# Bias matmuls over 64 partitions instead of 128 in an attention and expert kernel

## The chip, the cores and the metric

The kernel runs on one core of a Trainium2 chip. The metric is the device time of one execution in microseconds (us); lower is better. Three runs of the kernel before gave 611.53, 612.73 and 612.14 us, median 612.14.

## The reference

Two layers act on x, of shape (2, 2048, 128). The first is Performer attention with a feed-forward part, the second a shared expert plus the best two of eight experts. The change touches the attention's feature maps alone:

```python
def _phi(u, omega):
    proj = jnp.einsum('bhsk,mk->bhsm', u, omega)
    sq = 0.5 * jnp.sum(u * u, axis=-1, keepdims=True)
    stab = jnp.max(proj, axis=-1, keepdims=True)
    m = jnp.asarray(M, u.dtype)
    return jnp.exp(proj - sq - stab) / jnp.sqrt(m) + 1e-06
...
pq = _phi(q * scale, omega)
pk = _phi(k * scale, omega)
kv = jnp.einsum('bhsm,bhsk->bhmk', pk, v)
z = jnp.sum(pk, axis=2)
num = jnp.einsum('bhsm,bhmk->bhsk', pq, kv)
den = jnp.einsum('bhsm,bhm->bhs', pq, z)
out = num / den[..., None]
```

There are 16 heads of 8 elements and 32 features for each head, so 512 feature columns.

## The kernel before

For each of the two batches (b) TensorE first runs a loop over 16 tiles of 128 tokens (i), in four groups of 512 tokens (g). Per tile it makes q, k, v (pQKV, three float32r matmuls of 384 columns, lines 616 to 618, hi and lo parts), the raw k features (pPK, three matmuls of 512 columns) and the raw q features (pPQ, three more). VectorE takes maxima over the features of each head and sums of squares, adds them to one number per token and head, for q and for k, and splits each into a hi and a lo part (CHL). The bias that every feature needs, sq + stab, is thus held in 4 x 16 = 64 columns: q hi, q lo, k hi, k lo. CHL has 128 columns, of which the upper 64 are set to zero once (line 1152). TensorE turns CHL (line 667) so that these columns become partitions, and ScalarE copies the turned block to CT (line 935).

The bias is then spread over the 512 features by a matmul. For k, line 676 (`bias_k`) adds CT (the loaded weights) times selK (streamed, 512 columns) to pPK, and ScalarE's Exp (line 939) makes PK of it. For q, `features_q` computes the features of a whole group again, transposed, in four chunks c: three matmuls (lines 616 to 618) and line 705, selQ (the loaded weights) times CT (streamed, 512 columns), all into one bank pF; Exp (line 946) makes PQT. selQ and selK hold 1, 0 or -1 and are zero in the rows that they don't pick. They are built once by GpSimd: four affine_selects (line 460), two sums (lines 470 and 471), and two casts on VectorE (lines 1156 and 1157).

`sum_kv` (lines 685 and 690) accumulates k times v and the sum of k in four column blocks of 32: each of its 16 matmuls on line 690 uses a tile of 128 rows by 32 columns of the array, where the other matmuls of the loop use 128 by 128. In a batch's first sum_kv two matmuls of the full array stand ahead of these (line 685).

The order on TensorE is written out by hand: in step i the q, k, v and raw k features of tile i, the turn of the bias of tile i-1, the raw q features of tile i, bias_k(i-1), then sum_kv(i-2). features_q of a group stands behind steps 5, 9 and 17, and ahead of step 16. So in most steps line 676 stands between the last pPQ matmul and line 690. Every step's turn of the next group (line 623) is followed by a copy on ScalarE (line 950) and a difference on VectorE (line 1128).

Behind the loop come the attention's output (from line 741, then a pipeline of stages over the four groups), the feed-forward part and the routing; after both batches come the 40 blocks of the experts, and a last pass.

Of the kernel before, what the change touches and what calls it, by code (L numbers as in the profile page):

```python
# [33 lines left out]
F32R = mybir.dt.float32r  # L34
# [4 lines left out]
ALU = mybir.AluOpType  # L39
ACT = mybir.ActivationFunctionType  # L40
AX_X = mybir.AxisListType.X

P = 128
# [3 lines left out]
GW = T * P  # L47
# [3 lines left out]
H, K, M = 16, 8, 32  # L51
HM = H * M
# [27 lines left out]
def build(nc, xs, ys, sh, x, wqkv, wqkT, omT, wo, cols, rows, w1, w2, ew1T, ew2T, gwT, out):  # L80
# [4 lines left out]
    with ExitStack() as ctx:  # L85
        def sb(name, shape, dt=F32):
            return ctx.enter_context(nc.sbuf_tensor(name, shape, dt))

        def psum(name):
            return ctx.enter_context(nc.psum_tensor(name, [P, 512], F32))  # L90

        def sem(name):
            return ctx.enter_context(nc.semaphore(name))
# [16 lines left out]
        ident = sb("ident", [P, P])  # L110
        headmask = sb("headmask", [P, H])
        kvmask = sb("kvmask", [P, HC])
        selQ = sb("selQ", [P, HM], F32R)
        selK = sb("selK", [P, HM], F32R)
        headpick = sb("headpick", [P, H])
        nil = sb("nil", [P, P])
        ones_k = sb("ones_k", [P, M])
# [12 lines left out]
        SS = sb("SS", [P, 2, 2, H])  # L130
        CC = sb("CC", [P, 2, 2, H])
        CHL = sb("CHL", [P, 2, 4, 2, H], F32R)
        CT = sb("CT", [P, 2, GW], F32R)
        PK = sb("PK", [P, 2, CH, KW])
        PQT = sb("PQT", [P, GB, CH, GW])
        SV = sb("SV", [P, 2])
# [10 lines left out]
        MID = sb("MID", [P, 5, GW])  # L147
# [62 lines left out]
        def parts(flat, *widths):  # L210
            at = 0
            for w in widths:
                yield flat[:, at:at + w]
                at += w

        EW1, W_f, wqkT_f, omT_s, omBD_f, ones, sel_a, sel_b = parts(
            pq, (E + 1) * HID, 3 * D, 2 * P, M, HM, HM, HM, HM)
# [18 lines left out]
        pT, pQKV, pPQ = psum("pT"), psum("pQKV"), psum("pPQ")  # L236
# [21 lines left out]
        s_cT, s_ct, s_pkb, s_ek = sem("c_turned"), sem("c_copied"), sem("pk_biased"), sem("exp_k")  # L258
# [149 lines left out]
        def _(pool):  # L408
            eng = nc.gpsimd
            count = [0]  # L410

            def const(ins):
                count[0] += 1
                ins.then_inc(s_const, 1)

            def settle():

                pool.wait_ge(s_const, count[0])
# [38 lines left out]
            settle()  # L457

            def selector(dst, offset):
                const(eng.affine_select(out=dst.rearrange("p (h m) -> p h m", m=M),  # L460
                                        in_=sel_a.rearrange("p (h m) -> p h m", m=M),
                                        compare_op=ALU.is_equal, fill=0.0, base=-offset,
                                        pattern=[[-1, H], [0, M]], channel_multiplier=1))

            sel4 = [HT[:, i, :] for i in range(4)]
            for i in range(4):
                selector(sel4[i], i * H)
            settle()
            const(eng.tensor_tensor(MID[:, 0, :], sel4[2], sel4[3], ALU.add))  # L470
            const(eng.tensor_tensor(sel_b, sel4[0], sel4[1], ALU.add))
            settle()

            ints = HT[:, 0, 0:E + E + NK + NBLK].bitcast(I32)
# [138 lines left out]
        def _(pe):  # L613
            def three(o, a, b_, stop=True):

                nc.tensor.matmul(o, a[0], b_[0], start=True, stop=False)  # L616
                nc.tensor.matmul(o, a[0], b_[1], start=False, stop=False)  # L617
                return nc.tensor.matmul(o, a[1], b_[0], start=False, stop=stop)  # L618
# [51 lines left out]
            def bias_k(b, i):  # L670
# [3 lines left out]
                if b == 0 and i == 0:  # L674
                    pe.wait_ge(s_prep_v, NPREP)
                nc.tensor.matmul(pPK[i % 2][:], CT[:, g % 2, t * P:(t + 1) * P], selK[:],
                                 start=False, stop=True, skip_group_check=True).then_inc(s_pkb, 1)
# [17 lines left out]
            def features_q(b, g):  # L695

                xt = [v[:, g % 2, :] for v in (XTH, XTL)]
                for c in range(CH):
                    if b == 0 and g == 0 and c == 0:
                        pe.wait_ge(s_sc, 1)  # L700
                    if g * CH + c >= 2:
                        pe.wait_ge(s_eq, b * GB * CH + g * CH + c - 1)
                    w = [v[:, 3 * D + c * P:3 * D + (c + 1) * P] for v in (WH, WL)]
                    three(pF[c % 2][:], w, xt, stop=False)
                    nc.tensor.matmul(pF[c % 2][:], selQ[:, c * P:(c + 1) * P], CT[:, g % 2, :],
                                     start=False, stop=True).then_inc(s_fm, 1)
# [213 lines left out]
        def _(act):  # L920
            A = nc.scalar.activation
# [10 lines left out]
            def exp_k(b, i):  # L932
                g, t = i // T, i % T
                act.wait_ge(s_cT, b * NT + i + 1)
                A(CT[:, g % 2, t * P:(t + 1) * P], pT[:, 0:P], ACT.Copy).then_inc(s_ct, 1)
                act.wait_ge(s_pkb, b * NT + i + 1)
                if i >= 2:
                    act.wait_ge(s_kv, b * NT + i - 1)
                A(PK[:, i % 2, :, 0:P], pPK[i % 2][:].rearrange("p (c f) -> p c f", c=CH), ACT.Exp).then_inc(s_ek, 1)
# [22 lines left out]
            for b in range(B):  # L962
# [3 lines left out]
                for i in range(NT + 2):  # L966
                    if b == 0 and i in (1, 2, 3):
                        if i == 1:
                            act.wait_ge(s_ew1, 16)
                        for e in range(3 * i - 3, 3 * i):  # L970
                            sum_squares(e)
                    if b == 0 and i == 4:
                        act.wait_ge(s_const, NCONST)
                    if i < NT:
                        squares(b, i)
                    if i == NT:
                        exp_q(b, GB - 2)
                    if 1 <= i <= NT:
                        exp_k(b, i - 1)
                    if i % T == 1 and i > 1 and i // T != GB - 1:  # L980
                        exp_q(b, i // T - 1)
                    if i % T == 2 and i < NT - T:
                        hi_xn(b, i // T + 1)
# [112 lines left out]
        def _(dve):  # L1096
            v = nc.vector
            prep = [0]

            def prepared(ins):  # L1100
                prep[0] += 1
                ins.then_inc(s_prep_v, 1)
# [50 lines left out]
            prepared(v.memset(held[:], 0.0))  # L1153
            prepared(v.tensor_reduce(kvmask[:], headmask[:].rearrange("p (c j) -> p j c", c=CH), AX_X, ALU.add))
            dve.wait_ge(s_const, NMASKS + 11)
            prepared(v.tensor_copy(selK[:], MID[:, 0, :]))
            prepared(v.tensor_copy(selQ[:], sel_b))
            dve.wait_ge(s_const, NCONST)
            prepared(v.tensor_copy(BASE[:], ecap[:]))
            dve.wait_ge(s_prep_v, prep[0])  # L1160
# [46 lines left out]
            for b in range(B):  # L1207
                for i in range(NT):
                    g = i // T
# [12 lines left out]
                    if i % T == 1 and i > 1 or i == NT - 1:  # L1222
                        m = i // T - int(i % T == 1)
# [289 lines left out]
```

## Time and profile before

| | |
|---|---|
| median of the runs | 612.14 us |
| the profiled execution | 611.53 us |
| its span, first to last instruction | 609.8 us |
| TensorE matmuls, busy | 464.4 us, 76% |
| VectorE busy | 330.3 us, 54% |
| GpSimd busy | 273.6 us, 45% |
| ScalarE busy | 245.8 us, 40% |
| TensorE in the chain that ended last | 57% |

The span leaves out some 1.7 us ahead of the first and behind the last instruction. Busy shares are means over stages with different limits, so they don't tell what a matmul of one stage is worth; the chain of waits does. A matmul's recorded duration contains its way through the array, which overlaps with the next matmul. What it costs in a row of matmuls is the distance from start to start.

### The profile page before, as it was taken

What the parts mean: (1) busy time and instruction counts of PE and PEld (TensorE: products, weight loads), DVE (VectorE), ACT (ScalarE), POOL (GpSimd) and SP (SyncE); (2) the same over time, 40 slices, a digit from 0 to 9 for tenths busy, and PEclk for the clock granted to TensorE, in tenths of its full rate; (3) what the DMA queues carried; (4) which work ended last, traced back from release to release, by engine and by line L of the source; (5) the groups of instructions that cost most, each with busy time, mean ns of one, the idle gap of its engine ahead of it and who ended that gap; (6) DMA issues with size and microseconds to landing.
All of it is one profiled execution on the core that took longest, in us unless ns stands there. A gap on an engine that the chain in (4) does not pass through costs nothing.

```text
span 609.8 us, 11204 instructions
## 1 busy us (share of the span) xinstructions
PE 464.4 (76%) x3423; PEld 352.0 (58%) x3424; DVE 330.3 (54%) x1327; ACT 245.8 (40%) x482; POOL 273.6 (45%) x380
## 2 busy tenths in 40 slices
PE   4699997799578689998799848802999999999000
PEld 2467654376356567764456626601999898998000
DVE  6987743359896287771348989320223223232273
ACT  2455442253353255543244333400554444543043
POOL 7400000017747466000005766773466565666593
PEclk9899997799799899999779979965999999999655
DMA  8820000000002411000000000242222222221681
GB/s 287 312 74 1 2 1 1 0 1 1 2 0 72 134 42 37 0 3 0 1 1 0 2 1 27 89 142 76 67 76 84 71 79 74 74 79 42 194 296 73
DMA packets 26782, 38.39 MB, mean 63 GB/s; under 512 B 4465, under 2 KB 19185, under 8 KB 26481
## 3 DMA queue, kind: packets, MB, share of 16 engines
q1 hardware_dynamic: 20976, 26.15, 13.8%
q0 software_dynamic: 4608, 9.58, 4.6%
q10 hardware_dynamic: 1152, 2.10, 1.0%
q8 instruction: 25, 0.41, 0.3%
q14 instruction: 21, 0.16, 0.1%
HBM read 21.88 MB, written 15.93 MB: 62 GB/s over the span
## 4 chain that ended last, share of the span: by engine, by line
PE 57%; DVE 19%; POOL 8%; issue 8%; ACT 4%; DMA 3%; POOLq 0%; ACTq 0%; SPq 0%; DVEq 0%
PE pQKV L887 6%; PE pPQ L887 6%; PE pF L754 4%; DVE MID L1122 4%; DVE st L1112 3%; PE pQKV L845 3%; PE pF L616 3%; PE pKV L690 3%; POOL xs L505 3%; PE pPK L616 3%; PE pF L618 3%; PE pF L617 3%; PE pPK L618 3%; PE pPK L617 3%; DVE mv L1116 2%
## 5 line engine op out<-in xcount | busy, mean ns | idle before, releaser
L444 POOL TENSOR_TENSOR ve<-mv,eps 128x4 f32<-128x4 f32 x40 | 8.1, 203 | 215.0 <-DVE mv L1116 214.8
L578 POOL DMA_INDIRECT ys<-MID,PQT x80 | 77.7, 971 | 31.1 <-issue 30.8
L505 POOL DMA_INDIRECT xs<-PL,SLOT x64 | 62.0, 969 | 18.4 <-issue 18.1
L448 POOL TENSOR_TENSOR rs<-ve,halves 128x4 f32<-128x4 f32 x40 | 40.8, 1019 | 3.1
L887 PE MATMUL pPQ<-E,HT 128*128 x320 | 39.8, 277 | 1.0 <-ACT HT L1060 0.5
L1024 ACT ACTIVATE HT<-pPK,wunscale 128x512 f32<-128x512 f32 x32 | 21.2, 687 | 47.0 <-PE pPK L618 46.8
L887 PE MATMUL pQKV<-E,HT 128*128 x320 | 39.8, 277 | 0.0
L887 PEld LDWEIGHTS pPQ<-E,HT 128*128 128x128 f32 x320 | 37.3, 192 | 2.4 <-issue 1.8
L1012 ACT ACTIVATE HT<-pPK,cols_s 128x512 f32<-128x512 f32 x32 | 22.0, 687 | 41.0 <-PE pPK L791 40.3
L887 PEld LDWEIGHTS pQKV<-E,HT 128*128 128x128 f32 x320 | 37.3, 192 | 1.6 <-issue 1.3
L1415 DVE TENSOR_SCALAR MID<-pPQ,PQT 128x128 f32<-128x128 f32 x40 | 12.3, 346 | 47.3 <-PE pPQ L887 47.2
L1415 DVE TENSOR_SCALAR MID<-pQKV,PQT 128x128 f32<-128x128 f32 x40 | 12.2, 346 | 46.9 <-PE pQKV L887 46.9
L845 PE MATMUL pQKV<-E,HT 128*128 128x128 f32 x256 | 30.6, 278 | 4.5 <-ACT PK L1030 4.5
L1122 DVE TENSOR_SCALAR MID<-MID,mv,rs 128x128 f32<-128x128 f32 x96 | 32.0, 403 | 2.7 <-POOL rs L448 2.7
L845 PEld LDWEIGHTS pQKV<-E,HT 128*128 128x128 f32 x256 | 29.2, 192 | 4.9 <-ACT PK L1030 4.9
L799 PE MATMUL pQKV<-w_s,HT 128*128 128x128 f32 x256 | 30.2, 276 | 1.7 <-ACT HT L1012 1.7
L799 PEld LDWEIGHTS pQKV<-w_s,HT 128*128 128x128 f32 x256 | 29.2, 192 | 3.3 <-DVE MID L1292 3.3
L791 PE MATMUL pPK<-ATX,w_s 128*128 128x512 f32 x64 | 30.9, 610 | 0.0
L754 PE MATMUL pF<-PQT,KZ 128*32 128x512 f32 x128 | 25.2, 930 | 7.4 <-DVE ATX L1278 6.3
L1060 ACT ACTIVATE HT<-pF,wunscale 128x512 f32<-128x512 f32 x40 | 26.5, 688 | 7.5 <-PE pF L618 7.5
L1187 DVE TENSOR_REDUCE MX<-pPK 128x16 f32<-128x512 f32 x32 | 21.8, 681 | 13.8 <-PE pPK L618 13.7
L1060 ACT ACTIVATE HT<-pPK,wunscale 128x512 f32<-128x512 f32 x40 | 26.4, 687 | 7.1 <-PE pPK L618 7.1
(245 smaller groups left out, 1237.2 us busy)
## 6 DMA issues: line engine op xcount, KB each, us to landing
PQT<-xs SPq DMA_DIRECT2D x40, 132.0 KB, 2.2
MID<-ys SPq DMA_DIRECT2D x8, 512.0 KB, 4.4
PQT<-in_ew1T SPq DMA_DIRECT2D x1, 2304.0 KB, 9.9
E<-in_ew2T SPq DMA_DIRECT2D x1, 2304.0 KB, 8.7
X<-in_x SPq DMA_DIRECT2D x8, 256.0 KB, 6.8
HT<-in_ew1T SPq DMA_DIRECT2D x8, 256.0 KB, 4.2
sh<-PK SPq DMA_DIRECT2D x8, 256.0 KB, 2.6
PK<-sh SPq DMA_DIRECT2D x8, 256.0 KB, 4.3
```

The source lines that it names most:

```text
L448: eng.tensor_tensor(rs[:, j, g, :], ve[:, j, g, :], halves[:], ALU.pow).then_inc(s_rs[j], 1)
L505: eng.indirect_dma_start(xs, bass.IndirectOffsetOnAxis(SLOT[:, g, t, a:a + 1], 0), PL[:, g, t, a, :], None).then_inc(s_scat[g], 16)
L578: eng.indirect_dma_start(ys, bass.IndirectOffsetOnAxis(XS[q][:, t, ID_AT:ID_AT + 1].bitcast(U32), 0), Y[q][:, t, :], None).then_inc(s_ysc[ ...
L616: nc.tensor.matmul(o, a[0], b_[0], start=True, stop=False)
L617: nc.tensor.matmul(o, a[0], b_[1], start=False, stop=False)
L618: return nc.tensor.matmul(o, a[1], b_[0], start=False, stop=stop)
L754: m = nc.tensor.matmul(pF[a][c * M:(c + 1) * M, :], KZ[:, a, c * M:(c + 1) * M], PQT[:, g, c, :], start=True, stop=True, tile_position=(0, ...
L799: m = nc.tensor.matmul(pQKV[:, t * P:(t + 1) * P], HT[:, c, t * P:(t + 1) * P], w2_s[:, c, :], start=(c == 0), stop=(c == FC - 1))
L845: m = nc.tensor.matmul(pQKV[:, t * P:(t + 1) * P], HT[:, c, t * P:(t + 1) * P], E2[:, 0, c, :], start=(c == 0), stop=(c == EC - 1))
L887: m = nc.tensor.matmul(outs[q % 2][:, t * P:(t + 1) * P], h[:, c, t * P:(t + 1) * P], w, start=(c == 0), stop=(c == EC - 1))
L1060: A(HT[:, q % 2 * 2 + h, :], banks[q % 2 * 2 + h][:], ACT.Silu, scale=wunscale[:]).then_inc(s_si, 1)
L1122: s = v.tensor_scalar(dst(t), src[:, t * D:(t + 1) * D], mv[:, j, g, t, 0:1], rs[:, j, g, t:t + 1], ALU.subtract, ALU.mult)
```

## The change

The transposed bias CT and the selectors selQ and selK keep 64 partitions in place of 128.
```diff
-        selQ = sb("selQ", [P, HM], F32R)
-        selK = sb("selK", [P, HM], F32R)
+        selQ = sb("selQ", [64, HM], F32R)
+        selK = sb("selK", [64, HM], F32R)
...
-        CT = sb("CT", [P, 2, GW], F32R)
+        CT = sb("CT", [64, 2, GW], F32R)
...
             def selector(dst, offset):
-                const(eng.affine_select(out=dst.rearrange("p (h m) -> p h m", m=M),
-                                        in_=sel_a.rearrange("p (h m) -> p h m", m=M),
+                const(eng.affine_select(out=dst[0:64].rearrange("p (h m) -> p h m", m=M),
+                                        in_=sel_a[0:64].rearrange("p (h m) -> p h m", m=M),
...
-            const(eng.tensor_tensor(MID[:, 0, :], sel4[2], sel4[3], ALU.add))
-            const(eng.tensor_tensor(sel_b, sel4[0], sel4[1], ALU.add))
+            const(eng.tensor_tensor(MID[0:64, 0, :], sel4[2][0:64], sel4[3][0:64], ALU.add))
+            const(eng.tensor_tensor(sel_b[0:64], sel4[0][0:64], sel4[1][0:64], ALU.add))
...
-                A(CT[:, g % 2, t * P:(t + 1) * P], pT[:, 0:P], ACT.Copy).then_inc(s_ct, 1)
+                A(CT[:, g % 2, t * P:(t + 1) * P], pT[0:64, 0:P], ACT.Copy).then_inc(s_ct, 1)
...
-            prepared(v.tensor_copy(selK[:], MID[:, 0, :]))
-            prepared(v.tensor_copy(selQ[:], sel_b))
+            prepared(v.tensor_copy(selK[:], MID[0:64, 0, :]))
+            prepared(v.tensor_copy(selQ[:], sel_b[0:64]))
```

## Rows read from the trace of the kernel before

**Rows 1.** Windows: us, each engine's busy us (instructions), granted clock, DMA share, GB/s

```profile
33.00:83.00 50.00, 49.60 (x394) 35.89 (x383) 38.69 (x119) 24.97 (x62) 2.43 (x4) 1.00 0.03 9
217.50:274.00 56.50, 55.75 (x438) 39.83 (x437) 43.45 (x132) 27.88 (x70) 18.31 (x22) 1.00 0.06 21
90.00:126.00 36.00, 27.78 (x156) 14.19 (x156) 11.13 (x40) 12.18 (x18) 2.42 (x4) 0.81 0.00 0
```

**Rows 2.** Chain that ended last, one step of the loop: start, us, what

```profile
66.10 0.23 PE pPK L676
...
67.28 0.17 PE pQKV L617
...
68.33 0.11 PE pT L667
...
69.13 0.23 PE pPK L676
```

**Rows 3.** Waits of TensorE from 33 to 90 us: total us, times, longest

```profile
PE pPK L676 <- ACT CT L935: 0.7, 1, 0.7
PE pT L667 <- DVE XTL L1128: 0.4, 2, 0.2
```

**Rows 4.** Groups of instructions by form: array rows*columns, count, busy us, mean ns

```profile
L676 PE MATMUL pPK<-selK,CT 128*128 128x512 f32 x32 | 13.1, 411 | 2.2 <-ACT CT L935 2.2
L705 PE MATMUL pF<-CT,selQ 128*128 128x512 f32 x32 | 12.6, 394 | 0.0
```

**Rows 5.** Timeline around one sum_kv: start us, us, engine, instruction, [idle before]

```profile
65.71 0.39 PE L618 MATMUL pPQ<-WH,XTL 128*128 128x512 f32 x1
...
65.94 0.39 PE L676 MATMUL pPK<-selK,CT 128*128 128x512 f32 x1
...
66.26 0.43 PE L690 MATMUL pKV<-PK,VX 128*32 128x130 f32 x8
...
66.50 0.40 PE L690 MATMUL pKV<-PK,ones_k 128*32 128x130 f32 x8
...
66.83 0.19 PEld L616 LDWEIGHTS pQKV<-WH,XTH 128*128 128x128 f32 x1 [0.20 <-issue]
66.84 0.45 PE L616 MATMUL pQKV<-WH,XTH 128*128 128x384 f32 x1
...
67.12 0.34 PE L617 MATMUL pQKV<-WL,XTH 128*128 128x384 f32 x1
```

**Rows 6.** Timeline in one chunk of features_q

```profile
57.03 0.39 PE L705 MATMUL pF<-CT,selQ 128*128 128x512 f32 x1
57.26 0.40 PE L616 MATMUL pF<-XTH,WH 128*128 128x512 f32 x1
```

**Rows 7.** Timeline at a batch's last bias_k, behind features_q of the third group

```profile
83.06 0.27 PE L667 MATMUL pT<-ident,CHL 128*128 128x128 f32 x1
...
84.08 0.51 PE L676 MATMUL pPK<-selK,CT 128*128 128x512 f32 x1 [0.74 <-ACT CT L935]
...
84.51 0.43 PE L690 MATMUL pKV<-PK,VX 128*32 128x130 f32 x8
```

**Rows 8.** Timeline of TensorE in the first steps of the first batch

```profile
24.63 0.40 PE L667 MATMUL pT<-ident,CHL 128*128 128x128 f32 x1 [3.75 <-DVE CHL L1203]
...
26.11 0.63 PE L676 MATMUL pPK<-selK,CT 128*128 128x512 f32 x1
...
32.19 0.51 PE L676 MATMUL pPK<-selK,CT 128*128 128x512 f32 x1 [0.68 <-ACT CT L935]
```

**Rows 9.** Timeline of TensorE behind the second batch's first bias_k, ahead of tile 2's pPK

```profile
217.25 0.50 PE L616 MATMUL pPK<-WH,XTH 128*128 128x512 f32 x1 [0.82 <-ACT PK L939]
```

**Rows 10.** Timelines of GpSimd and VectorE while the selectors are built

```profile
7.22 2.74 POOL L460 TENSOR_SCALAR_AFFINE_SELECT HT<-PQT 128x512 f32<-128x512 f32 x4
...
11.27 1.58 POOL L471 TENSOR_TENSOR PQT<-HT 128x512 f32<-128x512 f32 x1
...
15.44 0.17 DVE L1159 COPY BASE<-ecap 128x8 f32<-128x8 f32 x1 [1.01 <-POOL leq L489]
```

## The prediction

> **What bounds the kernel now.** I first looked for who works without a break in the part that the change touches. In the loop over the tiles TensorE is busy 49.6 of 50 us in the first batch and 55.75 of 56.5 us in the second, at a granted clock of 1.00, which is 2.4 GHz, while VectorE, ScalarE and GpSimd leave room [rows 1]. The chain of waits says the same. One step of the loop lasts from one line 676 to the next, 66.10 to 69.13, so 3.03 us, and every piece in it is a matmul [rows 2]. Between 33 and 90 us TensorE waited for others only three times: once for the bias copy, twice for VectorE's low part behind a turn of the next group, 1.1 us in sum [rows 3]. So whatever makes a matmul of this loop later makes the kernel later, and behind the loop the work is serial: the attention's output needs the loop's sum and the last q features. Only what lies under one of those few waits is free. VectorE, ScalarE and GpSimd instructions of the loop wait for TensorE, not the other way about.
>
> **Part 1: the matmuls themselves.** There are 32 on line 676 and 32 on line 705, all of 512 streamed columns [rows 4]. In a row of matmuls such a one costs 0.23 us from start to start (57.03 to 57.26) [rows 6], and that is 512 columns at 2.4 GHz plus a little. The number of streamed columns stays 512 and so does that of loaded columns, 128. In these rows the cost follows the streamed columns: 384 of them cost 0.17 us and 512 cost 0.23 [rows 2], at the same 128 rows. No row shows fewer rows, so I take 0 for this part. Even if a result came out sooner, only an engine that waits for line 676's end would feel it, as at the batch's end [rows 7].
>
> **Part 2: the tile of the array.** This is the part that decides. The 64 matmuls now use a tile of 64 rows by 128 columns between neighbours of 128 by 128 or 128 by 32. The trace has no tile of 64 rows, but it has a change of tile in every step of the loop, at line 690, and its price can be read [rows 5].
> - Into the tile 128 by 32: from line 676 at 65.94 to line 690 at 66.26 are 0.32 us. From line 618 at 65.71 to line 676, without a change of tile, are 0.23. So the change holds the stream up by 0.09 us.
> - Out of it: the 16 matmuls of line 690 run in four rounds of four side by side, each round of 130 columns at the 0.11 us of a turn of 128 fp32 columns [rows 2]. The third round starts at 66.50, so the next matmul could start at 66.72. It starts at 66.84, 0.12 us late (0.114 before rounding). The weight load sat idle for 0.20 us ahead of it, with nothing to wait for but issue.
> - The load of the weights is no longer hidden. Normally it runs beside the matmul ahead. Behind the change, loads and matmul start together at 66.83 and 66.84, and from there to the next matmul are 0.28 us, where a matmul of 384 columns costs 0.17 [rows 2, 5]: 0.11 us for 128 columns of weights. The same 0.11 shows at the end of the batch, where line 676 can't load ahead because its weights, CT, come late: 84.08 to 84.51 are 0.43 us against 0.32 in the steady loop [rows 5, 7].
>
> So a change of tile ahead of a matmul with 128 columns of weights costs 0.09 + 0.11 = 0.20 us behind a matmul of 512 columns, and 0.114 + 0.106 = 0.22 out of a narrow tile. I take 0.20 for the way into the 64-row tile and 0.22 for the way back to the full array.
>
> The Trainium skill (TensorEngine Tiling (Array Packing), Key Properties) says that changing the tiling mode, not just the tile, drains TensorE, and it lists 64 by 128 as a mode of its own. This case's rows agree for the column tile, 0.09 to 0.11 us of standstill plus an exposed load, and no row here shows a row tile.
>
> **How many changes are new.** The way from line 676 to line 690 was a change before and stays one, so nothing is added there.
> - Into 64 rows at line 676: 32. At line 705, in each of the four chunks of each group: 32.
> - Back to 128 rows behind line 705: 32, as the next matmul is line 616, 667 or 741. Back behind line 676: in each batch twice, behind the first bias_k (no sum_kv follows) and behind the second (line 685 follows, on the full array): 4.
> - In all 100. Under a wait lie nine. In the first batch the first bias_k's two, ahead of 3.75 us of waiting for VectorE, and the third bias_k's one, which waited 0.68 us for CT [rows 8]. In the second batch the first bias_k's two, under 0.82 us of waiting for PK [rows 9]. In both batches the last bias_k's one, which waits 0.74 us for CT, and the one from line 705 to the turn at 83.06, which has that same wait behind it [rows 7].
>
> Exposed: 27 + 32 into the small tile, 30 + 2 out of it. The sum is 59 x 0.20 + 32 x 0.22 = 11.8 + 7.0 = 18.8 us. The two around 26.11 us run at the lower clock (a record of 0.63 us in place of 0.39 [rows 6, 8]) and may cost 0.1 us more each; one or two short waits for VectorE in the loop may take up as much. Both are left out. A step should go from 3.03 to 3.23 us, and a group's features_q, 16 matmuls of 0.23 us, from 3.7 to 5.4 us.
>
> **Bounds of that price.** Below: nothing, if tiles of 64 rows that start at partition 0 count as the same tile. In between: the standstill alone with the load still hidden, 91 x 0.09 = 8.2 us. Above: if the next matmul had to wait for the whole recorded duration of the one ahead, 0.39 in place of 0.23, and then load, it would be 0.16 + 0.11 = 0.27 us, so 24.6 us. I take 0.20 and 0.22, since they are measured on the same engine, with the same neighbours and the same weights, only with another shape of tile. A gain has no row that would give it.
>
> **Part 3: the other engines.** ScalarE's copy to CT and VectorE's casts keep their elements in each partition, and both engines have room in the loop [rows 1], so I take 0 for them. GpSimd's four affine_selects take 2.74 us, one of the sums 1.58 [rows 10]. They are on the chain at the start. If its time went with the partitions, the selectors would be ready some 2.8 us sooner (half of 2.74 and of two such sums). But VectorE was idle for only 1.01 us before line 1159 and busy before that, so at most 1.0 us would come of it. I take 0, since the elements of each partition stay as many and no row shows such an instruction over fewer partitions; the bound is a gain of 1.0.
>
> **Sum.** The profiled execution took 611.53 us. With 18.8 us it would take 630.3. The median of the runs before is 0.6 us above it, so I predict 612.1 + 18.8 = 630.9, say 631 us.
>
> **The rivals.**
> - The row tile costs nothing, because the array takes a 64-row matmul at partition 0 like a full one with zeros. For it: the lower rows held zeros before, and the trace shows no row tile that would speak against it. Against it: loads and matmuls stop at each change of the column tile. The time is 612.1, with a gain of GpSimd's 1.0 us at most 611.1. It decides if the distance from line 618 to line 705 stays 0.23 us. The Trainium skill (TensorE: Matmul & The Clock Gate, Why this matters for your kernels) says that a single matmul with a contraction of 32 takes the same time as one with 128; by that alone the time would be 612. Of the distance between neighbours of unlike tiles, no row here shows it.
> - Half the price: a standstill, but the load is pulled ahead, 612.1 + 8.2 = 620.3 us. For it: the row tile leaves the columns, and with them the path of the weights, as they are. Against it: behind line 690 the load waits too.
> - The full duration is waited for, 612.1 + 24.6 = 636.7 us. For it: 64-row sums may leave the array by another way than those that are still under way. Against it: the change of column tile does not wait that long.
> - The clock falls. The new gaps lie closest in features_q, 16 matmuls with eight changes in each of eight groups. If TensorE ran them at 1.2 GHz, each would take 0.24 us more (0.63 against 0.39 [rows 6, 8]): 128 x 0.24 = 31 us on top, so 662 us. For it: from 90 to 126 us the mean granted clock was 0.81 where TensorE was busy 27.8 of 36 us [rows 1]. Against it: gaps of 0.2 us leave it busy some 85% of the loop's time, and without any long pause.
> - Faster: nothing but GpSimd's 1.0 us, and only with a tile that costs nothing.
>
> **How the numbers follow.** The forecast, 628 to 634 us: 0.61. The full duration, 634 to 638: 0.09. The load stays hidden or some of the changes are cheaper, 616 to 628: 0.12. No cost: 0.14. Lower clock, above 638: 0.04. The range of 619 to 638 leaves out the case without cost, the clock, and the lowest end of the cheap case: 0.20 in all. A measurement of this kernel can tell about 0.2% from no change, which is 1.2 us. From the case without cost come 0.12 for the same and 0.02 for faster; the rest, 0.86, is slower.
>
> **What would show it.** In the timeline of the changed kernel: line 618 to 676 and 618 to 705 at 0.32 us instead of 0.23; line 676 to 690 at 0.43 instead of 0.32, as the load of CT is exposed; line 705 to 616 again some 0.43; line 616 to 617 behind it some 0.33. The weight load's row should show idle time on issue ahead of each. In the chain a step of 3.23 us. The stretches outside of the loop should not change. The prediction is wrong if these distances stay as they were, if they are far over 0.2 us each, or if the granted clock in the loop is below 1.00.

## The result and the profile after

The changed kernel takes 632.99 us (median of 4 runs, 631.84 to 634.09), against 612.0 us of the kernel before: a ratio of 1.0341, 95% interval 1.0321 to 1.0363. Its profiled execution took 631.46 us with a span of 629.7 us. That is 19.9 us more in this pair of traces and 21.0 us in the medians.

The timeline in one chunk of features_q, with matmuls (PE) and weight loads (PEld), answers to [rows 6]. Columns: start us, us, engine, line, instruction, [idle before].

```profile
61.66 0.39 PE L618 MATMUL pF<-XTH,WL 128*128 128x512 f32 x1
61.98 0.18 PEld L705 LDWEIGHTS pF<-CT,selQ 64*128 64x128 f32 x1 [0.35 <-issue]
61.98 0.49 PE L705 MATMUL pF<-CT,selQ 64*128 64x512 f32 x1
...
62.40 0.19 PEld L616 LDWEIGHTS pF<-XTH,WH 128*128 128x128 f32 x1 [0.24 <-issue]
62.40 0.50 PE L616 MATMUL pF<-XTH,WH 128*128 128x512 f32 x1
...
62.74 0.40 PE L617 MATMUL pF<-XTL,WH 128*128 128x512 f32 x1
```

Line 705 starts 0.32 us behind line 618, where it was 0.23. Line 616 starts 0.42 us behind line 705, also from 0.23, and line 617 0.34 us behind line 616. Each weight load behind a change starts together with its matmul and stood idle before, on issue alone. The next chunk's line 705 starts at 63.31, so a chunk takes 1.33 us instead of 0.93. That is 0.39 us before rounding, for two changes of tile.

The same around line 676, from the timeline (answers to [rows 5]):

```profile
66.95 0.40 PE L618 MATMUL pPQ<-WH,XTL 128*128 128x512 f32 x1
...
67.28 0.49 PE L676 MATMUL pPK<-selK,CT 64*128 64x512 f32 x1
...
67.70 0.43 PE L690 MATMUL pKV<-PK,VX 128*32 128x130 f32 x8
```

From line 618 to 676 are 0.33 us and from 676 to 690 0.42, before 0.23 and 0.32. In the chain of waits, one step of the loop (start, us, what; answers to [rows 2]):

```profile
71.38 0.42 PE pPK L676
71.80 0.58 PE pKV L690 x16
...
74.60 0.42 PE pPK L676
75.03 0.58 PE pKV L690 x16
```

The step is 3.23 us, as against 3.03. The waits of TensorE from 33 to 98 us (answers to [rows 3]), then windows of the loop of the first batch and of the stretch behind it (us, busy us of PE, PEld, DVE, ACT, POOL, granted clock, DMA share, GB/s):

```profile
PE pPK L676 <- ACT CT L935: 1.2, 2, 0.7
PE pT L667 <- DVE XTL L1128: 0.4, 2, 0.2
```

```profile
33.00:98.50 65.50, 64.36 (x449) 39.63 (x449) 40.76 (x127) 28.41 (x69) 2.42 (x4) 1.00 0.02 6
98.50:217.90 119.40, 91.81 (x600) 61.76 (x599) 76.00 (x385) 44.63 (x72) 53.54 (x64) 0.91 0.06 19
297.40:440.80 143.40, 94.08 (x596) 63.07 (x595) 78.53 (x386) 44.10 (x71) 69.97 (x83) 0.83 0.10 32
```

No new wait for another engine came into the loop, and its granted clock is still 1.00. Of the two waits for CT one is that of the third bias_k at 33.06 us, 0.66 us long; in the kernel before it waited 0.68 us at 32.19 [rows 8], just ahead of the window. The other, at the batch's end, fell from 0.74 to 0.58 us. The time is in the distances between matmuls.

The runs below are compared by where the time lies. From each trace I took the start of the third line 676 of a batch and the start of the turn on line 741; between them lies the loop. "Else" is the span less the two loops. All in us.

| kernel | median | against before, 95% | loop 1 | loop 2 | else |
|---|---|---|---|---|---|
| before | 612.0 | | 57.5 | 57.0 | 495.2 |
| changed | 633.0 | 1.0321 to 1.0363 | 65.5 | 65.2 | 499.0 |
| changed, again | 629.8 | 1.0277 to 1.0367 | 65.5 | 65.2 | 496.1 |
| before, again (two single runs) | 610.9, 610.7 | | 57.5, 57.5 | 57.0, 57.0 | 494.6, 494.4 |
| line 676 alone | 613.6 | 1.0007 to 1.0086 | 59.6 | 59.4 | 493.9 |
| line 705 alone | 625.0 | 1.0187 to 1.0284 | 63.4 | 62.9 | 494.2 |
| 96 partitions | 611.8 | 0.9971 to 1.0026 | 57.6 | 57.1 | 496.4 |
| line 705 in two halves | 631.8 | 1.0270 to 1.0376 | 65.5 | 65.3 | 500.3 |
| line 705 over 32 partitions | 633.1 | 1.0334 to 1.0369 | 65.5 | 65.2 | 500.4 |
| line 705 in pairs | 628.6 | 1.0248 to 1.0353 | 64.7 | 64.5 | 496.3 |
| sums of squares first | 610.4 | 0.9956 to 1.0012 | 57.7 | 57.0 | 495.2 |
| sum_kv in pairs | 614.6 | 1.0019 to 1.0079 | (see there) | | |

The loops come out the same to 0.1 us in every trace of one kernel. "Else" does not. Even the steps ahead of the first loop don't: the three traces of the kernel before reach the third line 676 at 31.62, 32.19 and 32.40 us.

### The profile page after: what moved, and what is told of

Same layout as the page of the kernel before. It is cut to its first block, busy times and chain, and to the rows that moved or that the text cites. A ratio compares the mean times of both kernels' runs of the same rounds, so it can differ in the third digit from the quotient of the medians.

```text
span 629.7 us, 11204 instructions
## 1 busy us (share of the span) xinstructions
PE 484.4 (77%) x3423; PEld 352.0 (56%) x3424; DVE 329.9 (52%) x1327; ACT 245.6 (39%) x482; POOL 274.0 (44%) x380
## 4 chain that ended last, share of the span: by engine, by line
PE 58%; DVE 19%; POOL 8%; issue 7%; ACT 4%; DMA 3%; POOLq 0%; ACTq 0%; SPq 0%; DVEq 0%
PE pQKV L887 6%; PE pPQ L887 6%; PE pF L754 4%; DVE MID L1122 4%; PE pF L616 4%; DVE st L1112 3%; PE pQKV L845 3%; PE pKV L690 3%; POOL xs L505 3%; PE pPK L616 3%; PE pF L618 3%; PE pF L617 3%; PE pPK L618 3%; PE pPK L617 3%; PE pF L705 2%
## 5 line engine op out<-in xcount | busy, mean ns | idle before, releaser
L1024 ACT ACTIVATE HT<-pPK,wunscale 128x512 f32<-128x512 f32 x32 | 21.1, 687 | 47.0 <-PE pPK L618 47.0
L946 ACT ACTIVATE PQT<-pF 128x512 f32<-128x512 f32 x32 | 19.1, 598 | 29.3 <-PE pF L705 29.3
L939 ACT ACTIVATE PK<-pPK 128x512 f32<-128x512 f32 x32 | 19.1, 598 | 26.4 <-PE pPK L676 26.4
```

## The experiments

**Each half alone.** Buffers as before; only one of the two matmuls takes 64 partitions.

```diff
-                nc.tensor.matmul(pPK[i % 2][:], CT[:, g % 2, t * P:(t + 1) * P], selK[:],
+                nc.tensor.matmul(pPK[i % 2][:], CT[0:64, g % 2, t * P:(t + 1) * P], selK[0:64],
```

> Buffers stay at 128 partitions; line 676 alone contracts over 64 of them (tile of 64 rows by 128 columns), line 705 over 128. Theory (the price is that of a change of the array's tile, 0.20 us each where it is exposed): 36 new changes, 7 of them under waits, so 29 x 0.20 = 5.8 us over before, some 618 us. Rival (the narrower copies and buffers of the other engines cost the time): they are undone here, so 612 us. Rival (each 64-row matmul is slower by itself, 21 us over 64 of them): 32 x 0.33 = 10.5 us, some 622.5 us.

```diff
-                    nc.tensor.matmul(pF[c % 2][:], selQ[:, c * P:(c + 1) * P], CT[:, g % 2, :],
+                    nc.tensor.matmul(pF[c % 2][:], selQ[0:64, c * P:(c + 1) * P], CT[0:64, g % 2, :],
```

> The other half: line 705 alone contracts over 64 partitions, line 676 over 128, buffers at 128. Theory of changes: 64 new ones, 2 under a wait, 62 x 0.20 = 12.4 us over before, some 624.5 us, and with the run of line 676 alone this adds up to some 18.2 us. Rival (each 64-row matmul costs the same by itself): 10.5 us, some 622.5 us, as for the k half. Rival (other engines): 612 us.

Line 676 alone gave 613.6 us, 4 us less than my theory and nearest to the rival without cost. Its loops, though, are longer by 2.1 and 2.4 us, where 12 exposed changes each would make 2.3 to 2.4, and the first steps of the batches by 1.3 and 0.5 us (the 1.3 is good to some 0.8, the spread above). Line 705 alone gave 625.0 us, with loops longer by 5.8 us each, for 31 changes. In the loops the halves add up to the changed kernel: 2.11 + 5.83 = 7.94 us in the first (it has 7.93), 2.36 + 5.85 = 8.21 in the second (it has 8.19). So the cost goes with the changes of tile and not with the number of 64-row matmuls, which is the same in both halves, and it is there with the other engines' work undone.

Why then only 1.9 us for the k half? The stretch between the loop of the second batch and the experts had become shorter. The same windows for the kernel before and for this one:

```profile
280.20:422.20 142.00, 92.88 (x596) 62.24 (x595) 78.22 (x386) 44.17 (x71) 70.05 (x83) 0.84 0.10 32
```

```profile
286.10:425.10 139.00, 90.04 (x595) 61.23 (x593) 78.59 (x386) 44.17 (x71) 69.98 (x83) 0.86 0.10 33
```

The same work took 3.0 us less at a mean granted clock of 0.86 instead of 0.84. I come back to this below.

**96 partitions.** The changed kernel with 96 in place of 64 everywhere.

```diff
-        CT = sb("CT", [64, 2, GW], F32R)
+        CT = sb("CT", [96, 2, GW], F32R)
```

It takes 611.8 us, 1.00 times before. The timeline:

```profile
57.18 0.39 PE L618 MATMUL pF<-XTH,WL 128*128 128x512 f32 x1
57.41 0.40 PE L705 MATMUL pF<-CT,selQ 96*128 96x512 f32 x1
57.65 0.39 PE L616 MATMUL pF<-XTH,WH 128*128 128x512 f32 x1
```

Distances of 0.23 and 0.24 us. (The first number of a form is the rows of the operands; the tile of the array is 128 by 128 here.) So 96 partitions in place of 128 cost nothing on any engine, with the tile as it was.

**Line 705 in two halves.** Twice the 64-row matmuls, with no more changes of tile.

```diff
-                    nc.tensor.matmul(pF[c % 2][:], selQ[:, c * P:(c + 1) * P], CT[:, g % 2, :],
-                                     start=False, stop=True).then_inc(s_fm, 1)
+                    for h in range(2):
+                        a = slice(h * GW // 2, (h + 1) * GW // 2)
+                        m = nc.tensor.matmul(pF[c % 2][:, a], selQ[:, c * P:(c + 1) * P], CT[:, g % 2, a],
+                                             start=False, stop=(h == 1))
+                    m.then_inc(s_fm, 1)
```

> The changed kernel, with line 705's matmul of 512 streamed columns cut in two of 256 with the same weights: 64 matmuls of 64 rows there in place of 32, one right behind the other, and as many changes of tile as in the changed kernel. Theory of changes: the second half adds nothing or a few ns, so some 633 us (up to 634). Rival (a 64-row matmul pays by itself, whoever its neighbour is): 32 x 0.2 to 0.33 us more, 639 to 643 us.

The loops take 65.5 and 65.3 us, as in the changed kernel, and the median is 631.8 us. The timeline shows both halves in the place of one:

```profile
60.20 0.40 PE L618 MATMUL pF<-XTH,WL 128*128 128x512 f32 x1
60.52 0.50 PE L707 MATMUL pF<-CT,selQ 64*128 64x256 f32 x2
60.95 0.50 PE L616 MATMUL pF<-XTH,WH 128*128 128x512 f32 x1
```

From the first half to line 616 are 0.43 us. The rival by which each 64-row matmul pays falls.

**Line 705 over 32 partitions.**

```diff
-                    nc.tensor.matmul(pF[c % 2][:], selQ[:, c * P:(c + 1) * P], CT[:, g % 2, :],
+                    nc.tensor.matmul(pF[c % 2][:], selQ[0:32, c * P:(c + 1) * P], CT[0:32, g % 2, :],
```

> The changed kernel with line 705 over 32 partitions (selQ is zero outside of its first 32), so a tile of 32 rows by 128 columns there, while line 676 keeps 64 rows. As many changes of tile as in the changed kernel. Theory (a change costs a standstill of the stream and an exposed load of 128 columns, whatever the number of rows): loops of 65.4 and 65.2 us, the kernel at 629 to 633 us, line 618 to 705 at 0.33 us. Rival (the price goes with how many rows differ): more or less than that by a third, loops 2 us longer or shorter.

Loops of 65.5 and 65.2 us, the same as with 64. The median of 633.1 us is just above what was expected. The timeline:

```profile
61.48 0.39 PE L618 MATMUL pF<-XTH,WL 128*128 128x512 f32 x1
61.80 0.49 PE L705 MATMUL pF<-CT,selQ 32*128 32x512 f32 x1
62.22 0.50 PE L616 MATMUL pF<-XTH,WH 128*128 128x512 f32 x1
```

Distances of 0.32 and 0.42 us, as with 64 rows. Between 64 and 32 rows the price does not change.

**Line 705 in pairs.** Half the changes in features_q.

```diff
-                for c in range(CH):
...
+                for p in range(0, CH, 2):
+                    for c in (p, p + 1):
...
                         three(pF[c % 2][:], w, xt, stop=False)
-                    nc.tensor.matmul(pF[c % 2][:], selQ[:, c * P:(c + 1) * P], CT[:, g % 2, :],
-                                     start=False, stop=True).then_inc(s_fm, 1)
+                    for c in (p, p + 1):
+                        nc.tensor.matmul(pF[c % 2][:], selQ[:, c * P:(c + 1) * P], CT[:, g % 2, :],
+                                         start=False, stop=True).then_inc(s_fm, 1)
```

> The changed kernel with another order in features_q: the three full-array matmuls of chunks 0 and 1, then line 705 for both, then the same for chunks 2 and 3. The 64-row matmuls are as many, the changes of tile around them half as many: 4 in a group of 4 chunks instead of 8. Theory of changes: each group saves 4 x 0.195 = 0.78 us and loses some 0.45 us to one wait for ScalarE's Exp (chunk 2 waits until chunk 0 has left its bank), so the loops take 64.1 us each instead of 65.4, the kernel some 630 us, and the second line 705 follows the first after 0.23 us. Rival (each 64-row matmul pays by itself): nothing saved, only the wait, loops of 67 us, some 636 us.

```profile
42.23 0.73 PE L707 MATMUL pF<-CT,selQ 64*128 64x512 f32 x2
...
43.47 0.50 PE L616 MATMUL pF<-XTH,WH 128*128 128x512 f32 x1 [0.51 <-ACT PQT L948]
```

The loops shrank by 0.7 and 0.8 us, not by 1.3. The direction is that of the theory (the rival asked for 1.6 us more), the size about half. The price of the changes held. Leaving the waits out, the distances between the matmuls of features_q, from start to start, sum to 3.1 us less in each loop than in the changed kernel, for 8 pairs of changes fewer: 0.39 us a pair, as counted. I had the second line 705 wrong, which starts 0.34 us behind the first and not 0.23, but that only shows where the load of the way in is paid. What I had too small was the waits. TensorE's, from 32.9 to 98 us:

```profile
PE pF L616 <- ACT PQT L948: 1.9, 4, 0.5
PE pPK L676 <- ACT CT L937: 1.5, 2, 0.8
```

From start to start each of the four waits for Exp costs 0.51 to 0.58 us, 2.1 us in a loop and not 1.8. And the last line 676 of each batch starts 1.16 us behind its turn, in the changed kernel 0.91: 0.25 us that I had not counted.

**Can the other change of tile be saved?** The loop already pays for line 690's tile in each step. This is the kernel before, with sum_kv for two tiles at a time.

```diff
-                    if i >= 2:
-                        sum_kv(b, i - 2)
+                    if i >= 3 and i % 2:
+                        sum_kv(b, i - 3)
+                        sum_kv(b, i - 2)
...
-                if i >= 2:
-                    act.wait_ge(s_kv, b * NT + i - 1)
-                A(PK[:, i % 2, :, 0:P], pPK[i % 2][:].rearrange("p (c f) -> p c f", c=CH), ACT.Exp).then_inc(s_ek, 1)
+                if i >= 3:
+                    act.wait_ge(s_kv, b * NT + i - 2)
+                A(PK[:, i % 3, :, 0:P], pPK[i % 2][:].rearrange("p (c f) -> p c f", c=CH), ACT.Exp).then_inc(s_ek, 1)
```

The swap on VectorE alone, for comparison:

```diff
-                dve.wait_ge(s_pq, k)
-                v.tensor_reduce(MX[:, i % 2, 0, :], pPQ[:].rearrange("p (h m) -> p h m", m=M), AX_X,
-                                ALU.max).then_inc(s_mxq, 1)
                 dve.wait_ge(s_sq, k)
                 v.tensor_reduce(SS[:, i % 2], SQ[:, i % 2, :].rearrange("p (a h k) -> p a h k", a=2, k=K), AX_X,
                                 ALU.add).then_inc(s_ss, 1)
+                dve.wait_ge(s_pq, k)
+                v.tensor_reduce(MX[:, i % 2, 0, :], pPQ[:].rearrange("p (h m) -> p h m", m=M), AX_X,
+                                ALU.max).then_inc(s_mxq, 1)
```

> The kernel before, with one swap on VectorE: the sums of squares ahead of the maxima of the raw q features in each step, so that the bias is ready about 0.35 us sooner behind the last pPQ matmul. TensorE waits for it only once or twice in a batch in the kernel before. Theory: TensorE bounds the loop, so the loops lose 0 to 0.3 us each, 611 to 612 us. It is the comparison for the next run.

> The kernel before (128 partitions everywhere), with that swap and with sum_kv for two tiles at a time in every second step, a third PK buffer and a fourth VX buffer. The changes into and out of the 128 by 32 tile fall from one pair in a step to one pair in two steps. Theory of changes: seven pairs fewer in each batch, each 0.09 + 0.03 into it and 0.11 + 0.11 out of it, 0.34 us: 4.8 us less, of which the last two tiles of each batch give back some 0.3 us each; loops of 55.2 and 54.7 us, the kernel some 607.5 us. Rival (VectorE's bias chain, 1.75 us from the last pPQ matmul, takes over in the steps without a sum, where TensorE has 1.7 us of work): up to 7 x 0.1 to 0.4 us given back in each batch, 609 to 612 us.

The swap changes nothing, as expected. The pairs make the kernel 0.5% slower: 614.6 us, 1.0019 to 1.0079 times before. That is above both the 607.5 us of the theory and the 609 to 612 us of the rival. From the start of the span to line 741 the first batch takes 89.5 us (before 89.7), and from the first line 616 of the second batch to its line 741 it takes 71.4 us (before 71.0). So most or all of the 2.4 us saved in each batch was lost again. TensorE's waits from 33 to 90 us:

```profile
PE pPK L676 <- ACT CT L936: 0.7, 1, 0.7
PE pT L667 <- DVE XTL L1129: 0.7, 2, 0.4
PE pPK L616 <- ACT PK L940: 0.7, 4, 0.2
```

Against [rows 3] there are four new waits for ScalarE's Exp: in a step without a sum, TensorE comes back to the bank of pPK before Exp has emptied it. The idle times understate them. From start to start each puts line 616 off by 0.33 us and exposes the weight load behind it, 1.7 us in each batch. There is also a longer wait for VectorE's low part, 0.3 to 0.5 us. I had named VectorE's bias chain as the rival; it was mostly ScalarE and a PSUM bank. The 3.8 us of the median are more than this: in the trace, the stretch behind the first loop took 121.2 us at a granted clock of 0.89, before 119.5 at 0.91.

```profile
89.50:210.70 121.20, 94.47 (x600) 63.48 (x598) 75.97 (x385) 44.62 (x72) 53.57 (x64) 0.89 0.06 19
```

No version here beats the kernel before.

**The same kernels again.** The changed kernel and two traces of the one before.

> The changed kernel once more, to tell what of the 21 us lies outside of the two loops. In its trace the loops and their first steps hold 17.4 us more than before, the rest of the span 2.5 us more. Theory (the rest is the lot of the granted clock and of the last pass, which moves from run to run by as much): the two loops take 65.4 and 65.2 us again, to 0.2, and the rest of the span differs from the first trace by 1 us or more either way; the median is 629 to 633 us. Rival (the rest belongs to the change): the rest is again 2 to 3 us longer than before, 633 us.

> The kernel before once more, for a second trace: how much of the time outside of the two loops moves by itself. Theory: loops of 57.5 and 57.0 us again, to 0.2, and the time outside of them off the first trace's by 1 us or more either way, with the granted clock. Rival: it stays within 0.5 us, and what the changed kernel had more outside of the loops is then its own.

> The same as the run ahead, a third trace of the kernel before, with the same two expectations.

The loops repeat to 0.1 us. Outside of them the changed kernel's second trace has 496.1 us where its first has 499.0, as the theory had it, and the kernel before has 495.2, 494.6 and 494.4. So most of the 3.8 us that the first pair of traces showed outside of the loops is not fixed. Of the two expectations for the kernel before, neither holds cleanly: it moved by 0.6 and 0.8 us.

## Why the prediction was right, point by point

**What bounds the kernel.** Right. TensorE without a break, and each delay in the loop arrived at its end.

**Part 1, the matmuls themselves.** Right: with 96 partitions nothing changes, with two halves neither.

**Part 2, the price.** The way into the small tile was right: a standstill of 0.09 us and an exposed load of 0.10 to 0.11. The way back behind a matmul of 512 columns was mis-sized. I took 0.22 us from line 690, and it is 0.19, the 0.39 us of a chunk less 0.20. The 0.114 us of standstill belongs behind the small matmuls of line 690. Behind 512 columns it is 0.09 in both directions. Over the 30 changes back from line 705 that is 0.9 us too much.

The Trainium skill (TensorEngine Tiling (Array Packing), Key Properties) has a drain at each change of mode and none at a change of tile within one. The runs agree for row tiles too: 0.09 us of standstill and an exposed load at each change, and no standstill between neighbours of one mode. For the load, the Trainium skill (TensorE: Matmul & The Clock Gate, LDWEIGHTS (loading the stationary operand)) gives columns divided by 1.2 in ns, whatever the rows; for 128 columns that page makes it 107 ns, an estimate. The exposed loads of 0.10 to 0.11 us agree at the full clock, with 128, 64 and 32 rows. At the lower clock one took 0.16 us (below).

**The count and the covers.** The forecast for the loops and first steps was 18.8 us. The traces have 7.9 + 8.2 us in the loops and 0.9 + 0.4 us in the steps before the third bias_k, 17.4 us. Besides the 0.9 us of the price, shorter waits for VectorE took up some 0.2 us in the first loop and 0.1 in the second, which I had named and left out, and the load behind each turn on line 741, 0.1 us, lies behind the end of what I call the loop. (The 0.9 us of the first steps is not the changes' alone, as these steps move by themselves and run partly at the lower clock.) The cover at a batch's end held: line 676 waited 0.58 us for CT (before 0.74) and starts 0.91 us behind the turn, before 1.02:

```profile
90.54 0.33 PE L667 MATMUL pT<-ident,CHL 128*128 128x128 f32 x1
91.45 0.49 PE L676 MATMUL pPK<-selK,CT 64*128 64x512 f32 x1 [0.58 <-ACT CT L935]
```

Two exposed changes lie where the clock was at its lower level, 1.2 GHz. There the distance between matmuls of 512 columns is 0.43 us (25.38 is 0.43 behind line 617). The timeline of the changed kernel, then of the kernel before:

```profile
25.38 0.63 PE L618 MATMUL pPQ<-WH,XTL 128*128 128x512 f32 x1
25.93 0.79 PE L676 MATMUL pPK<-selK,CT 64*128 64x512 f32 x1
26.66 1.23 PE L685 MATMUL pKV<-PK,nil 128*128 128x260 f32 x2
27.82 0.66 PE L690 MATMUL pKV<-PK,VX 128*32 128x130 f32 x8
```

```profile
25.68 0.63 PE L618 MATMUL pPQ<-WH,XTL 128*128 128x512 f32 x1
26.11 0.63 PE L676 MATMUL pPK<-selK,CT 128*128 128x512 f32 x1
26.54 1.07 PE L685 MATMUL pKV<-PK,nil 128*128 128x260 f32 x2
27.54 0.66 PE L690 MATMUL pKV<-PK,VX 128*32 128x130 f32 x8
```

From line 618 to 676 are 0.55 us and from 676 to line 685 0.73, and the pair on line 685 takes 1.23 us in place of 1.07, as the load of the way back is exposed inside it: 0.16 us. From line 618 to 690 that makes 2.44 us against 1.86, so 0.59 us before rounding for the two changes. In the second batch, at full clock, the same two cost 0.39 us from line 618 to 690 (1.38 against 0.99). So the 0.1 us more for each that I had named and left out did come, 0.2 us in all.

**Part 3.** Right: no gain. Over 64 partitions the four affine_selects take 3.14 us and the two sums 1.26 and 1.28. Over 128 the selects took 2.74 us and one sum 1.58 in the first trace of the kernel before [rows 10], but in its second 3.15, 1.26 and 1.27. The differences come between traces of one kernel too, and are not the partitions'. The changed kernel, then the second trace of the kernel before:

```profile
7.15 3.14 POOL L460 TENSOR_SCALAR_AFFINE_SELECT HT<-PQT 64x512 f32<-64x512 f32 x4
10.37 1.26 POOL L470 TENSOR_TENSOR MID<-HT 64x512 f32<-64x512 f32 x1
11.60 1.28 POOL L471 TENSOR_TENSOR PQT<-HT 64x512 f32<-64x512 f32 x1
```

```profile
7.17 3.15 POOL L460 TENSOR_SCALAR_AFFINE_SELECT HT<-PQT 128x512 f32<-128x512 f32 x4
```

**The rivals.** No cost, half the price, and the wait for the full duration are all out by the distances. The clock did not fall in the loop (1.00). But I took from this that the clock plays no part, and I wrote that the stretches outside of the loop should not change. That step failed: they moved by -1 to +5 us.

**The sum.** 631 us predicted, 633.0 measured in the first comparison and 629.8 in a later one. The loops and the steps ahead of them explain 17.4 of the 19 to 21 us. The rest, 2 to 4 us, lies outside of them. So two misses pull against each other: the changes cost 1.4 us less than the 18.8 forecast, and 2 to 4 us that I had put at nothing came on top. That the total came within 2 us of the forecast is in part luck.

## What the runs showed that I had not expected

Stretches that the edit does not touch changed their length, and they did so together with the granted clock. Behind each loop the same work follows in all 13 traces. Its time at the lower clock is twice (1 - mean clock) times its length, as there are two levels. From line 741 to the second batch's first line 616 it took 117.1 to 121.3 us, of which 17 to 27 at the lower clock. From the second batch's line 741 to the first turn of the experts it took 139.1 to 143.5 us, of which 39 to 52. In both stretches each us more at the lower clock goes with some 0.35 us more of length, with 0.3 to 0.5 us of scatter. The loops had no time at the lower clock in any trace.

The first of these stretches differs between two executions of one kernel. In a third trace of the kernel before and in the second of the changed kernel it took 117.7 and 117.1 us, in their first traces 119.5 and 119.4:

```profile
89.89:207.57 117.68, 90.87 (x599) 62.59 (x598) 76.56 (x385) 44.66 (x72) 53.64 (x64) 0.93 0.06 19
98.45:215.55 117.10, 90.50 (x599) 61.47 (x599) 76.03 (x385) 44.66 (x72) 53.64 (x64) 0.93 0.06 19
```

The second repeats within a kernel: 143.3 us in both traces of the changed kernel, 141.9 to 142.0 in the three of the kernel before. So part of what lies outside of the loops comes back each time with the change, and part does not.

The single runs say the same of the whole. Across the 49 runs of the kernel before that stood beside the experiments, the time falls by 0.44 us for each 0.001 of mean granted clock, with 1.0 us of scatter around the line (607.1 us at 0.906, 616.4 at 0.891). The 11 runs of the changed kernel have a mean clock of 0.8935 and a mean time of 631.4 us. On the line of before, 0.8935 would be 614.0 us, which leaves 17.4 us for the change. But the mean clock is not a fair measure between the two kernels, as the added time in the loops runs at full clock and raises it. By the time at the lower clock (134.1 us against 123.0, at 0.34 us each) the line gives 615.3 us and leaves 16.1. So the change costs 16 to 17 us by this reckoning, and the 17.4 us of the traces agree with its upper end. What decides how much of a stretch runs at the lower clock has not been tried, and no run holds the clock fixed. That the remaining 2 to 4 us are the clock's is thus shown only by the two running together.

## What to carry to other kernels

In these kernels a matmul over 64 or 32 partitions got a smaller tile of the array by itself, and between full-array matmuls each change of tile cost 0.19 to 0.2 us: a standstill and a weight load that nothing hides. 128 partitions, half of them zeros, or 96, pay none of this. So count the changes of tile in a stream that is never idle, not the rows. Saving a change by reordering is worth less than its price as soon as another engine's bank or copy then comes late: look first at which engine has to be done when the stream comes back sooner. And compare kernels by the stretch that was changed as well as by the total, when the rest of the span moves by 1 to 5 us with the clock.
